# A gated cross-attention stack: ternary products as two rounded parts, int8 scales stored in two pieces

## The diff under test

In the ternary stage, every 4-byte product of the tokens is replaced by two products of the rounded type `F32R`: ScalarE's copies of `xnT` and `hiddenT` now write the rounded high part, VectorE subtracts it from the bank's values and writes the low part, and TensorE multiplies first the high and then the low part with the weights, into the same bank. The weights, `-s`, 0 or `s` with `s` in bfloat16, are held in the rounded type. VectorE, not ScalarE, now raises `copied` for these banks. In the int8 stage, the scales are stored in two pieces, the 11 up columns after the up integers and the 2 down columns after the down integers; only the up load is issued in the setup block, and nothing there waits for its landing; the down load is issued by SyncE in the loop block. VectorE waits for each load in tile 0, where it first reads it. The four semaphores of these transfers are kept over the setup's reset, and cleared by one more reset after the loop.

```diff
+                                  "silu_done hidden most_copied added " + bank_sems("s", 4) + " " + bank_sems("t", 2) + " " + bank_sems("y", 1),
+                   kept="up_stored down_stored up_scales down_scales")
...
+                sy.wait_ge(s["up_ints"], 1)
+                sy.dma_start(w["scales"][0:WIDE].rearrange("(k p) -> p k", p=128), w_scale[:, 0:NU],
+                             allow_slow_non_contiguous=True).then_inc(s["up_stored"], 16)
                 sy.wait_ge(s["down_ints"], 1)
-                sy.dma_start(w["scales"].rearrange("(k p) -> p k", p=128), w_scale[:, :],
-                             allow_slow_non_contiguous=True).then_inc(s["stored"], 16)
-                sy.wait_ge(s["stored"], 16)
-                sy.dma_start(up_all[:, :], w["scales"][0:WIDE].unsqueeze(0).to_broadcast([128, WIDE])).then_inc(s["stored"], 16)
-                sy.dma_start(down_all[:, :], w["scales"][WIDE:WIDE + D].unsqueeze(0).to_broadcast([128, D])).then_inc(s["stored"], 16)
-                sy.wait_ge(s["stored"], 48)
+                sy.dma_start(w["scales"][WIDE:WIDE + D].rearrange("(k p) -> p k", p=128), w_scale[:, NU:NU + 2],
+                             allow_slow_non_contiguous=True).then_inc(s["down_stored"], 16)
+                sy.wait_ge(s["up_stored"], 16)
+                sy.dma_start(up_all[:, :], w["scales"][0:WIDE].unsqueeze(0).to_broadcast([128, WIDE])).then_inc(s["up_scales"], 16)
...
             with nc.Block() as block:
+                @block.sync
+                def _(sy):
+                    sy.wait_ge(s["down_stored"], 16)
+                    sy.dma_start(down_all[:, :], w["scales"][WIDE:WIDE + D].unsqueeze(0).to_broadcast([128, D])
+                                 ).then_inc(s["down_scales"], 16)
...
                         elif op == "up":
+                            if u == 0:
+                                v.wait_ge(s["up_scales"], 16)
...
                         elif op == "out":
                             bank, copied = yb.get(v, u)
+                            if u == 0:
+                                v.wait_ge(s["down_scales"], 16)
...
             st.reset()
+        st.reset(st.kept)
...
-        fcT, projT = st.sb("fcT", [128, 2, HID]), st.sb("projT", [128, HID // 128, D])
+        fcT, projT = st.sb("fcT", [128, 2, HID], F32R), st.sb("projT", [128, HID // 128, D], F32R)
+        xnT_high, xnT_low = ([st.sb(f"{n}{i}", [128, 2, 128], F32R) for i in range(2)] for n in ("xnT_high", "xnT_low"))
...
-        hiddenT = [st.sb(f"hiddenT{i}", [128, HID // 128, 128]) for i in range(2)]
+        hiddenT_high, hiddenT_low = ([st.sb(f"{n}{i}", [128, HID // 128, 128], F32R) for i in range(2)]
+                                     for n in ("hiddenT_high", "hiddenT_low"))
...
                                 for k in range(2):
-                                    mm = pe.matmul(bank[:, :], lns[u % 2].xnT[:, k, :], fcT[:, k, i * 512:(i + 1) * 512],
-                                                   start=(k == 0), stop=(k == 1))
+                                    for part in (xnT_high, xnT_low):
+                                        mm = pe.matmul(bank[:, :], part[u % 2][:, k, :], fcT[:, k, i * 512:(i + 1) * 512],
+                                                       start=(k == 0 and part is xnT_high), stop=(k == 1 and part is xnT_low))
                                 mm.then_inc(filled, 1)
...
                             for n in range(8):
...
-                                mm = pe.matmul(bank[:, 0:D], hiddenT[u % 2][:, n, :], projT[:, n, :], start=(n == 0), stop=(n == 7))
+                                for part in (hiddenT_high, hiddenT_low):
+                                    mm = pe.matmul(bank[:, 0:D], part[u % 2][:, n, :], projT[:, n, :],
+                                                   start=(n == 0 and part is hiddenT_high), stop=(n == 7 and part is hiddenT_low))
                             mm.then_inc(filled, 1)
...
                             layernorm_end(v, s, ln, u)
+                            v.wait_ge(s["rows_high"], u + 1)
+                            bank, copied = tb.get(v, u)
+                            v.tensor_tensor(xnT_low[u % 2][:, :, :].rearrange("p k n -> p (k n)"), bank[:, 0:D],
+                                            whole(xnT_high[u % 2][:, :, :]).rearrange("p k n -> p (k n)"), ALU.subtract).then_inc(copied, 1)
...
                         elif op == "turn":
+                            for i in range(2):
+                                v.wait_ge(s["turned_high"], 2 * u + i + 1)
+                                bank, copied = sb.get(v, ("hT", u, i))
+                                at = slice(4 * i, 4 * i + 4)
+                                v.tensor_tensor(hiddenT_low[u % 2][:, at, :].rearrange("p j n -> p (j n)"), bank[:, :],
+                                                whole(hiddenT_high[u % 2][:, at, :]).rearrange("p j n -> p (j n)"),
+                                                ALU.subtract).then_inc(copied, 1)
                             v.wait_ge(s["summed"], u + 1)
...
                         if op == "rows":
-                            bank, copied = tb.get(a, u)
+                            bank, _ = tb.get(a, u)
...
-                            a.activation(lns[u % 2].xnT[:, :, :].rearrange("p k n -> p (k n)"), bank[:, 0:D], ACT.Copy).then_inc(copied, 1)
+                            a.activation(xnT_high[u % 2][:, :, :].rearrange("p k n -> p (k n)"), bank[:, 0:D], ACT.Copy
+                                         ).then_inc(s["rows_high"], 1)
...
                         elif op == "turn":
                             for i in range(2):
-                                bank, copied = sb.get(a, ("hT", u, i))
+                                bank, _ = sb.get(a, ("hT", u, i))
...
-                                a.activation(hiddenT[u % 2][:, 4 * i:4 * i + 4, :], bank[:, :].rearrange("p (j n) -> p j n", j=4),
-                                             ACT.Copy).then_inc(copied, 1)
+                                a.activation(hiddenT_high[u % 2][:, 4 * i:4 * i + 4, :], bank[:, :].rearrange("p (j n) -> p j n", j=4),
+                                             ACT.Copy).then_inc(s["turned_high"], 1)
```

More of the change, by code:

```diff
@@ L1483, in ffn_int8 @@
     with ExitStack() as ctx:
-        st = Stage(nc, ctx, "f0", "load stored v up_ints down_ints q_ready var_ready rstd_ready xn_ready "
-                                  "silu_done hidden most_copied added " + bank_sems("s", 4) + " " + bank_sems("t", 2) + " " + bank_sems("y", 1))
+        st = Stage(nc, ctx, "f0", "load v up_ints down_ints q_ready var_ready rstd_ready xn_ready "
+                                  "silu_done hidden most_copied added " + bank_sems("s", 4) + " " + bank_sems("t", 2) + " " + bank_sems("y", 1),
+                   kept="up_stored down_stored up_scales down_scales")
         s = st.sem
@@ L2025, in ffn_ternary @@
         st = Stage(nc, ctx, "f2", "load v ints var_ready rstd_ready xn_ready hidden summed ms_ready "
-                                  "h_rstd " + bank_sems("s", 4) + " " + bank_sems("t", 2) + " " + bank_sems("y", 2))
+                                  "h_rstd rows_high turned_high " + bank_sems("s", 4) + " " + bank_sems("t", 2) + " " + bank_sems("y", 2))
         s = st.sem
```

## The program it belongs to

```python
def _layernorm(x, axis=-1, eps=1e-05):
    m = jnp.mean(x, axis=axis, keepdims=True)
    v = jnp.var(x, axis=axis, keepdims=True)
    return (x - m) / jnp.sqrt(v + eps)

# int8 stage: x + tanh(g) * _L0_ffn_ref(_layernorm(x), w_gate_up, w_down)
def _quant_dequant(v, axis):
    scale = jnp.max(jnp.abs(v), axis=axis, keepdims=True) / QMAX          # QMAX = 127
    scale = jnp.maximum(scale, EPS)
    q = jnp.clip(jnp.round(v / scale), -QMAX, QMAX)
    return q * scale
...
gate_up = jnp.einsum('bsh,oh->bso', xq, w1q)                              # 256 -> 2 x 704
h = jax.nn.silu(gate) * up
return jnp.einsum('bsi,oi->bso', hq, w2q)                                 # 704 -> 256

# ternary stage: x + tanh(g) * _L2_ffn_ref(_layernorm(x), W_fc, W_proj)
wg = w.astype(jnp.bfloat16).reshape(-1, 64)
scale = jnp.clip(jnp.mean(jnp.abs(wg), axis=-1, keepdims=True), 1e-08, None)
qs = jnp.clip(jnp.round(wg / scale), -1.0, 1.0) * scale                   # -s, 0 or s, in bfloat16
...
h = jnp.square(jax.nn.relu(jnp.einsum('bsd,hd->bsh', x, w1)))             # 256 -> 1024
return jnp.einsum('bsh,dh->bsd', _rms_norm(h), w2)                        # 1024 -> 256
```

## Baseline

| what | value |
|---|---|
| three runs | 4578.97, 4576.9, 4564.07 us; median 4576.9 |
| the profiled execution: its own time, its span | 4567.26 us, 4565.5 us |
| granted TensorE clock, mean of the span | 0.935 |
| busy: TensorE, VectorE, ScalarE, GpSimd | 3923.5, 2624.7, 2142.5, 1509.0 us |
| int8 stage, its loop | about 508 to 658 us, from 551 us |
| ternary stage, its loop | about 2660 to 2782 us, from 2698 us |

### Profiler output for the unedited kernel

One profiled execution on the slowest core, in us unless ns is written; L12 is line 12 of the kernel. 1 busy time (PEld: TensorE's weight loads), 2 busy tenths in 40 slices (PEclk: granted clock), 3 DMA queues, 4 the chain that ended last, 5 costly groups with the idle time before them and its releaser, 6 DMA issues. The chain is left out here.

```text
span 4565.5 us, 80253 instructions
## 1 busy us (share of the span) xinstructions
PE 3923.5 (86%) x30658; PEld 3421.6 (75%) x30658; DVE 2624.7 (57%) x6077; ACT 2142.5 (47%) x3578; POOL 1509.0 (33%) x1058
## 2 busy tenths in 40 slices
PE   6999439997999898688998857599999999999977
PEld 5777328896777797577777734489999999999976
DVE  6778564445666444566666645455555555555545
ACT  5787413332444343456666533344444444444433
POOL 3333003341000132111111103465656565556532
PEclk9999759998999899799999979799999999999998
DMA  3333115550000232111111012400010101001002
GB/s 122 100 108 107 41 49 172 166 135 9 1 1 1 73 119 66 61 54 46 40 54 46 21 56 77 125 28 28 30 31 24 33 28 33 24 28 33 28 1 73
DMA packets 168197, 259.38 MB, mean 57 GB/s; under 512 B 75916, under 2 KB 141644, under 8 KB 159036
## 3 DMA queue, kind: packets, MB, share of 16 engines
q1 hardware_dynamic: 167820, 254.25, 18.6%
HBM read 236.25 MB, written 17.98 MB: 56 GB/s over the span
## 5 line engine op out<-in xcount | busy, mean ns | idle before, releaser
L692 DVE CUSTOM_DVE_ANT_0 xh_soft<-xh_s,xh_mask 128x500 f32<-128x500 f32 x768 | 486.8, 675 | 113.8 <-PE xh_s L604 108.1
L614 PEld LDWEIGHTS xh_t<-tables,xh_soft 128*125 128x125 f32 x3072 | 377.1, 194 | 82.4 <-issue 41.2
L614 PE MATMUL xh_t<-tables,xh_soft 128*125 128x128 f32 x3072 | 418.5, 289 | 23.5 <-ACT xh_probsT L856 15.1
L856 ACT ACTIVATE xh_probsT<-xh_t 125x512 f32<-125x512 f32 x640 | 340.3, 598 | 169.5 <-PE xh_t L614 168.7
L1343 DVE CUSTOM_DVE_ANT_0 xg_soft<-xg_s,xgw_mask 128x500 f32<-128x500 f32 x384 | 246.5, 677 | 283.8 <-PE xg_s L1253 282.4
L876 POOL TENSOR_TENSOR xh_ctx_low<-xh_ctxT,xh_ctx_high 128x1000 fp32r<-128x1000 f32 x96 | 223.7, 2348 | 559.6 <-ACT xh_ctx_high L836 555.9
L849 ACT ACTIVATE xh_soft<-xh_soft,xh_neg_max 128x1500 f32<-128x1500 f32 x256 | 393.2, 1542 | 23.6 <-DVE xh_neg_max L700 23.6
L1397 ACT ACTIVATE xg_soft<-xg_soft,xg_neg_max 128x1500 f32<-128x1500 f32 x128 | 198.2, 1548 | 332.1 <-DVE xg_neg_max L1347 332.1
L1442 POOL TENSOR_TENSOR xg_soft<-xg_soft,xg_recip 128x1500 f32<-128x1500 f32 x128 | 344.2, 2689 | 10.0
L1277 PE MATMUL xg_o<-xg_probsT,xg_values 125*128 125x224 f32 x1536 | 303.0, 354 | 6.2 <-ACT xg_probsT L1404 5.3
L1277 PEld LDWEIGHTS xg_o<-xg_probsT,xg_values 125*128 125x128 f32 x1536 | 287.2, 191 | 7.2 <-ACT xg_probsT L1404 5.6
(11 more groups left out here) (513 smaller groups left out, 10766.2 us busy)
## 6 DMA issues: line engine op xcount, KB each, us to landing
xh_ctxT<-ctxT SPq DMA_DIRECT2D x32, 1500.0 KB, 7.3
xh_values<-ctx SPq DMA_DIRECT2D x16, 1500.0 KB
x_ctxT<-ctxT SPq DMA_DIRECT2D x16, 1500.0 KB, 22.3
x_ctx_rows<-ctx SPq DMA_DIRECT2D x16, 1500.0 KB
xgw_raw<-ctxT SPq DMA_DIRECT2D x48, 500.0 KB, 4.0
f1b_weight<-f_weights SPq DMA_DIRECT2D x32, 448.0 KB, 4.7
xh_mask<-mask_BxSxS_ff SPq DMA_DIRECT2D x32, 328.1 KB
f1b_wgu<-f_wgu SPq DMA_DIRECT2D x33, 256.0 KB, 2.7
```

Of the source, the lines that this page charges most:

```text
L614: mm = pe.transpose(bank[0:KC, i * 128:(i + 1) * 128], soft[m % 8][:, n * KC:(n + 1) * KC], ident)
L692: v.tensor_tensor_reduce(soft[m % 8][:, j * THIRD:(j + 1) * THIRD], bank[:, 0:THIRD], add, 1.0, -3.0e38, ALU.add, ALU.max, tops[g % 2][:, ...
L856: a.activation(probsT[m % 4][:, 4 * q:4 * q + 4, :], bank[0:KC, :].rearrange("p (i n) -> p i n", i=4), ACT.Copy).then_inc(copied, 1)
```

## Timing with the edit

The edit saved 0.65% of the run time.

The changed kernel takes 4545.96 us, the median of five runs (4536.61 to 4551.35), against 4576.9 for the kernel before, run beside it. The ratio is 0.9935, with a 95% interval of 0.9922 to 0.9948: some 30 us less, against a forecast of 4549 us. The profiled execution has 4536.61 us of its own, 30.65 less than that of before.

What follows compares the result with a forecast made beforehand. It took the int8 setup to end in transfers and the ternary turn to wait on the up product. -9.8 and -13.5 us on 4567.26 gave 4544, plus 4.8 made 4549 us, range 4533 to 4566.

Steps and rivals of the forecast that it cites:

- The setup: Int8 setup: earlier up store lets VectorE's first loop instruction come at 540.65 instead of 550.95, 10.3 us less.
- That rival: Int8 setup: the first store completes only with the second, giving -17 us in all, 4555 us; chance 0.10.
- The cover of the up scales' wait: Int8 loop start: load lands in 3.8 us, covered by 3.8 us of norm and quantising; uncovered, up to 2.05 us.
- The added reset: Int8 stage: one more clear and barrier costs between 0 and 1.4 us, taken as 0.5.
- The ternary turn: Ternary loop: turn falls from 9.94 to 7.51 us at full clock, bounded by ScalarE's queue; 8 x 2.43 = 19.5 us saved.
- The clock: Ternary loop: TensorE's idle gap grows from 1.74 to 2.4 us, bringing 3 clock falls of 2 us, 6 us lost.
- The forecast's 13.5: Ternary loop: net saving of 13.5 us after clock falls, between -19.5 and +8.
- the rival in which the clock holds: Ternary loop: no clock falls, so the whole 19.5 us is saved, -29.3 in all, 4543 us; chance 0.16.
- The rule on gaps: Ternary loop: the skill warns only of idle gaps longer than 2.4 us; by it the clock holds, saving 19.5 us.
- a clock low throughout the loop: Ternary loop: turns of 10.9 us, 8 us lost, -1.8 in all, 4570 us, no change; chance 0.14.
- another clock in the next stage: 210 us after the ternary loop: mean clock 0.73 cancels the gain, 0.68 ends at 4589; chance 0.08.
- The sum: Whole kernel: -9.8 - 13.5 = -23.3 on 4567.26 gives 4544, plus 4.8 toward the runs' median, 4549 us; chance 0.52.

Runs made afterwards that it cites:

- the variant with the long stall: Changed kernel with the int8 down store issued behind the up scales' load instead of ahead: load landed after 11.4 us, VectorE waited 4.44 us.
- the longer square: Changed kernel with one more ScalarE square of the hidden values per ternary turn, into an unread buffer: turns 8.19 us at full clock.
- the up product alone: Changed kernel with the ternary down product back in one 4-byte part, up product in two rounded parts: turns 8.78 us where the clock holds.
- the ternary part alone: Kernel before with only the ternary stage taken from the changed kernel: ratio 0.9947, 21.8 us less by the medians, loop 65.5 us.
- the two store orders: Changed kernel with the int8 down store issued behind the up load, or only after it landed: load landed after 11.4 and 4.4 us.

## Looking back

### Why the prediction was right, and where it was not

- **The setup**: forecast 10.3 us less, measured 11.42 (42.58 to 31.16). The store landed after 9.5 us, not 10.0, and the loop began 0.89 us after SyncE's last issue (537.48 - 536.59), not 1.40. Two stores did not land together: 536.25 and 542.6. That rival is out.
- **The cover of the up scales' wait**: the load's price was wrong. The step took 3.8 us for the load from a row in which no store was beside it; the change itself puts a store beside it. The load took 7.5 us, used up the 3.8 us of cover, and held the first eviction up by 0.35 us. Over the seven profiles of this int8 part it cost 0 to 0.35 us, so the cover just about held.
- **The added reset**: forecast 0.5 us; from the end of the last add to the next stage's first transfer it is now 1.18 us, 0.80 before: 0.38. The loop gave back 1.60 us in all: these two, and 0.9 us that lie within the spread of the other profiles with this int8 part (107.8 to 109.4 us from the loop's start to the next stage, the variant with the long stall aside). The part's net, 9.8 us in the sum, is 11.42 - 1.60 = 9.8: it meets the forecast by luck, through errors of both signs.
- **The ternary turn**: forecast 7.51 us with ScalarE's queue as the next bound; measured 7.23. The first relu starts 2.01 us after ScalarE's first copy (2.21 forecast), and the next rows 1.21 us after the first square (1.30 forecast). The queue as the bound is shown by the longer square (0.96 us more a turn) and by the up product alone (8.78). The products cost what the other stages' records said, 0.12 us a step, and the subtractions are hidden.
- **The clock**: the mis-sized term. Forecast three falls at 2 us, 6 us; the profile shows one, and 1.46 us is what one costs. Over five profiles with the changed ternary loop (the two of the changed kernel, the ternary part alone, the two store orders) five of the 25 gaps of 2.17 us brought a fall, not 6 in 10. It was one in each profile, behind the last of the five gaps in four profiles and behind the first in the fifth, so these look less like 25 independent chances than like one fall a loop. The loop's 20.2 us are 1.50 and 1.25 of the first two turns, 5 x 2.71 of the full ones, and 3.9 of what follows, that fall included. The forecast's 13.5 had the fall term 4.5 us too large and the turns 8 x 0.28 = 2.2 us too long, which together make up the difference. So the measured loop lies where the rival in which the clock holds put it (19.5), though the clock did fall.
- **The rule on gaps**: the Trainium skill (TensorE: Matmul & The Clock Gate, section "Why this matters for your kernels") warns only of gaps longer than these; the trace agrees for 20 of the 25 gaps and not for five, nor for four of five in the run with the up product alone.
- **The other rivals**: a clock low throughout the loop did not come about, nor did another clock in the next stage: 0.81 and 143.17 us of TensorE's work in 210 us, as before.
- **The sum**: 9.8 + 20.2 = 30.0 of the profiled executions' 30.65; what is left is spread over stages that were not edited, such as 2.05 us less ahead of the int8 stage and 1.07 more behind it. The forecast worked out 4544 us for the profiled execution, which took 4536.61, 7.4 less: the loop's 6.7 and most of a microsecond elsewhere. That the median, 4545.96, lies only 3 us under the forecast is luck: this execution is 9.35 us under the median, and the forecast had added 4.8.

### What to carry to other kernels

When a wait is moved into a stage and said to be covered, price the transfer with what the change itself puts beside it, not with a row in which it ran alone. When products become faster, follow the ring to the next queue and to both of its items that wait for the product: here the turn went from the up product's end to ScalarE's queue, and with that queue reordered straight back. A clock term needs how often and how much: falls cost 1.5 us here, and of the five gaps of 2.17 us in a loop one brought a fall.

### What the runs showed of the hardware

- A large load lands late with a small store under way beside it. The 704 KB load landed in 6.9 to 7.5 us with a 1 KB store under way ahead of it, in 11.4 with the store right behind it, and in 4.4 and 4.7 with none (3.8 in the earlier trace rows). In the run with 11.4 all its bytes had moved after 4.5 us; what holds the landing back is not shown.
- The time of the stores of single 4-byte numbers does not go with their size: 5.5 KB landed in 9.5 to 10.4 us, 1.0 KB in 9.0 to 10.0, and in 12.3 right behind the load. The packets of the first, in the changed kernel from 526.6 to 531 us:

```profile
DMA packets 1424, 0.01 MB, mean 1 GB/s; under 512 B 1424, under 2 KB 1424, under 8 KB 1424
```

- That is about one for each of its 1408 numbers. The Trainium skill (DMA: Bandwidth & Descriptors, section "Rules for kernel authors") says that a view with a strided last dimension becomes one descriptor per element; the trace agrees. What makes the landing late is not shown.
- The length of TensorE's idle gap alone does not say whether the clock falls. It fell after 5 of 25 gaps of 2.17 us in the changed loop, after 4 of 5 as long with the 4-byte down product, after 3 of 5 of 3.05 to 3.11 us, and after single gaps of 1.74 us in three kernels. What else decides stays open.
